# A long-convolution mixer with symmetric products in 40 columns, the Toeplitz matrix as the moving operand, and the row layout kept by shuffles and permutation matmuls

## The chip, the cores and the metric

One core of one Trainium2 chip runs the whole program, in float32 except where the attention of a later stage uses other types. The metric is the device time of one execution in microseconds (us). Three runs of the kernel before gave a median of 6706.47 us (6705.43 to 6711.04).

## The reference, cut to what matters

The program is a chain of four layers on `x` of shape (16, 256, 512): a convolution mixer, a depth mixer, a quantised cross attention and two experts. The change touches only the first one, `x + L0_xattn(ctx, ctx, layernorm(x))`:

```python
def _L0_xattn_ref(k, v, q, ssm_kernel, D, head_dim):     # k = v = ctx, q = layernorm(x), head_dim 8
    B, HD, L = k.shape                                   # 16, 256, 512
    H = HD // head_dim                                   # 32 heads
    kv = jnp.einsum('bhil,bhjl->bijhl', k_, v_)          # all 8 x 8 products of a head's rows
    y = causal convolution of kv with ssm_kernel[h] along l (by FFT, 512 long)
    out = y + kv * D[None, None, None, :, None]
    out = jnp.einsum('bijhl,bhil->bjhl', out, q_)        # weighed with q and summed over i
    return out as (B, HD, L)
```

Because k and v are the same tensor, the product of rows i and j is the product of rows j and i.

## The kernel before, in words

`conv_mixer` works head by head, 32 heads. One head's tile is 128 rows, (batch, row i of 8), by 512 columns l. Per head:

- SP loads the head's rows of x (`x_t`), of the context (`c_t`) and the kernel window (`g_raw`), L148 to L151, and later the residual into `x1` (L160); it stores `x1` and `hid` (L156, L157). Loads of the head two further on wait for the turned q (`q_turned`).
- TensorE turns the context into columns, four 128-column transposes into `ps_c` (L258), and flips the kernel window into `ps_g` (L261), which gives a Toeplitz matrix `g_t`. In `middle` it does the causal convolution as 20 matmuls of 512 columns (L282): the Toeplitz block is the stationary operand, the products `kv` are the moving one. Eight results, one for each quarter of l (`to`) and half of the columns, go through four PSUM banks `ps_y`. Then it turns q of the next head (L270), and in `tail` the result (`mixed`) back into rows (L293).
- ScalarE copies `ps_c` to `cT` (L314), `ps_g` to `g_t` (L316) and the turned q to `qT` (L324), and takes the two square roots (L318, L329).
- GpSimd makes all 64 products of a batch's 8 rows, 1024 columns for each quarter of l (L233, four instructions), and adds `hid` to `x1` (L242).
- VectorE takes mean and variance (L350 to L354), the reciprocal (L358) and normalises (L360), for q in `front` and for the new x in `tail`. In `middle` it weighs each of the eight results with q (L381) and reduces eight columns to one (L388). In `tail` it adds the turned result to the residual (L401) and computes the router's score (L407).

The order is written out by hand in `pipelined`, the same on each engine: `front` of head k+1, `middle` of head k, `tail` of head k-1, and so on. Each engine runs its own instructions strictly in that order, and semaphores tie the engines together. `conv_done` and `conv_used` pass the PSUM banks between TensorE and VectorE; `kv_ready`, `c_kept` and `g_kept` pass the operands. Behind the mixer stands a barrier, and the other stages follow.

## Time and profile before

| | before |
|---|---|
| median of three runs | 6706.47 us |
| the profiled execution: time, span | 6713.05 us, 6711.3 us |
| TensorE matmul busy | 5995.2 us, 89% of the span |
| VectorE, ScalarE, GpSimd busy | 4171.7, 3603.8, 963.5 us |
| TensorE's mean granted clock | 0.945 |
| first and last pass of the mixer's convolution start at | 24.2 and 774.3 us |

### The profile page before, as it was taken

What the parts mean: (1) busy time and instruction counts of PE and PEld (TensorE: products, weight loads), DVE (VectorE), ACT (ScalarE), POOL (GpSimd) and SP (SyncE); (2) the same over time, 40 slices, a digit from 0 to 9 for tenths busy, and PEclk for the clock granted to TensorE, in tenths of its full rate; (3) what the DMA queues carried; (4) which work ended last, traced back from release to release, by engine and by line L of the source; (5) the groups of instructions that cost most, each with busy time, mean ns of one, the idle gap of its engine ahead of it and who ended that gap; (6) DMA issues with size and microseconds to landing.
All of it is one profiled execution on the core that took longest, in us unless ns stands there. A gap on an engine that the chain in (4) does not pass through costs nothing. (4 is left out here: it accounts for less than half of the span.)

```text
span 6711.3 us, 98710 instructions
## 1 busy us (share of the span) xinstructions
PE 5995.2 (89%) x27490; PEld 2194.5 (33%) x27490; DVE 4171.7 (62%) x11082; ACT 3603.8 (54%) x4948; POOL 963.5 (14%) x886
## 2 busy tenths in 40 slices
PE   8888687787867999999999999999999996999999
PEld 3444233333322222223222222222222223444444
DVE  5666533314577888888888888888888873112211
ACT  1000002201105999999998999899998992110110
POOL 3333200000171102110111111110111000000000
PEclk9999898998989999999999999999999998999999
DMA  2222210133233111101110111101110102000000
GB/s 67 67 67 66 76 65 16 39 106 101 55 87 54 22 25 27 23 20 25 26 23 20 26 25 27 22 21 25 25 23 20 24 17 99 25 19 31 25 6 13
DMA packets 327970, 260.17 MB, mean 39 GB/s; under 512 B 224502, under 2 KB 241174, under 8 KB 327336
## 3 DMA queue, kind: packets, MB, share of 16 engines
q1 hardware_dynamic: 327464, 254.19, 15.4%
q8 instruction: 223, 3.65, 0.2%
q14 instruction: 283, 2.32, 0.1%
HBM read 159.12 MB, written 52.02 MB: 31 GB/s over the span
## 5 line engine op out<-in xcount | busy, mean ns | idle before, releaser
L2029 ACT ACTIVATE x_expd<-x_ps_s,x_k_step_h 128x1024 f32<-128x1024 f32 x2048 | 2281.1, 1116 | 22.9 <-PE x_ps_s L1967 11.9
L2102 DVE TENSOR_SCALAR x_levels<-x_expd 128x1024 bf16<-128x1024 f32 x2048 | 1514.6, 741 | 40.8 <-ACT x_expd L2029 32.1
L2090 DVE CUSTOM_DVE_ANT_0 x_larger<-x_ps_side,x_gaps 128x512 bf16<-128x512 f32 x2008 | 1386.2, 690 | 35.1 <-PE x_ps_side L1948 22.5
L2041 ACT ACTIVATE x_gaps<-x_ps_side 128x512 f32<-128x512 f32 x2008 | 1194.7, 595 | 176.4 <-PE x_ps_side L1936 158.8
L1967 PE MATMUL x_ps_s<-x_q_aug,x_k_aug 102*128 102x512 bf16 x4096 | 1094.0, 387 | 54.4 <-ACT x_expd L2029 53.3
L1985 PE MATMUL x_ps_d<-x_expd,x_ones 128*32 128x512 f32 x8208 | 1096.6, 612 | 0.0
L1948 PE MATMUL x_ps_side<-x_k_peak,x_q_peak 96*128 96x512 bf16 x2008 | 800.4, 399 | 76.7 <-DVE x_part_peak L2090 71.4
L1936 PE MATMUL x_ps_side<-x_k_peak,x_q_peak 96*128 96x512 bf16 x2008 | 782.6, 390 | 76.7 <-issue 54.9
L282 PE MATMUL a_ps_y<-a_kv,a_g 128*128 128x512 f32 x1280 | 610.7, 636 | 80.2 <-DVE a_prod L381 79.5
L1948 PEld LDWEIGHTS x_ps_side<-x_k_peak,x_q_peak 96*128 96x128 bf16 x2008 | 194.7, 97 | 1298.5 <-DVE x_part_peak L2090 1218.5
L1967 PEld LDWEIGHTS x_ps_s<-x_q_aug,x_k_aug 102*128 102x128 bf16 x4096 | 394.9, 99 | 604.9 <-ACT x_expd L2029 281.4
L2358 PE MATMUL f_ps_b<-f_b_t,f_inner 128*128 128x512 f32 x1024 | 448.5, 601 | 0.8 <-ACT f_inner L2397 0.8
L2397 ACT ACTIVATE f_inner<-f_ps_a,f_bias_a 128x512 f32<-128x512 f32 x128 | 88.0, 687 | 670.2 <-PE f_ps_a L2347 670.1
L2088 DVE MEMSET x_waited<- 128x1 f32 x2048 | 120.8, 59 | 520.5 <-PE x_ps_side L1948 505.5
L2347 PE MATMUL f_ps_a<-f_hT,f_a_t 128*128 128x512 f32 x1024 | 440.8, 592 | 0.0
L2470 DVE SCALAR_TENSOR_TENSOR f_out<-f_ps_b,f_mask,f_out 128x512 f32<-128x512 f32 x32 | 24.0, 751 | 667.4 <-PE f_ps_b L2358 667.4
L1981 PE MATMUL x_ps_o<-x_levels,x_v_h 128*32 128x512 bf16 x4104 | 416.8, 396 | 0.6 <-DVE x_levels L2102 0.6
L1867 POOL TENSOR_TENSOR x_minus_peak<-x_peak,q_step 128x16 f32<-128x16 f32 x32 | 7.3, 229 | 2826.7 <-DVEq L2096 2826.7
L282 PEld LDWEIGHTS a_ps_y<-a_kv,a_g 128*128 128x128 f32 x1280 | 260.3, 206 | 425.7 <-issue 321.2
L324 ACT ACTIVATE a_qT<-a_ps_q 128x512 f32<-128x512 f32 x32 | 19.2, 599 | 527.9 <-PE a_ps_q L270 527.9
L381 DVE TENSOR_TENSOR a_prod<-a_ps_y,a_qT 128x512 f32<-128x512 f32 x256 | 172.6, 683 | 208.6 <-PE a_ps_y L282 208.4
L1985 PEld LDWEIGHTS x_ps_d<-x_expd,x_ones 128*32 128x32 f32 x8208 | 254.3, 110 | 97.1 <-issue 7.6
(303 smaller groups left out, 5379.0 us busy)
## 6 DMA issues: line engine op xcount, KB each, us to landing
a_x<-in_x SPq DMA_DIRECT2D x64, 256.0 KB, 3.4
x_q_peak<-qT SPq DMA_DIRECT2D x32, 384.0 KB
x_k_aug<-kT SPq DMA_DIRECT2D x32, 384.0 KB
x_exp_sum<-inverses SPq DMA_DIRECT2D x33, 256.0 KB
a_c<-in_ctx SPq DMA_DIRECT2D x32, 256.0 KB, 3.8
a_graw<-kernel_padded SPq DMA_DIRECT2D x32, 256.0 KB, 3.9
base<-a_x SPq DMA_DIRECT2D x32, 256.0 KB, 2.9
hidden<-a_hid SPq DMA_DIRECT2D x32, 256.0 KB, 2.9
```

Of the source, the lines that this page charges most:

```text
L282: m = pe.matmul(ps_y[n % 4][:], g_t[u][:, (to - frm) * P:(to - frm + 1) * P], kv[u][:, frm, half * 512:(half + 1) * 512], start=(frm == 0) ...
L1936: pe.matmul(side_bank(0, g), q_peak[:, tile * P:(tile + 1) * P], k_peak[0:PARTS, (2 * pair + 1) * CHUNK:(2 * pair + 2) * CHUNK], start=Tru ...
L1948: pe.matmul(side_bank(1, g), q_peak[:, tile * P:(tile + 1) * P], k_peak[0:PARTS, 2 * pair * CHUNK:(2 * pair + 1) * CHUNK], start=True, sto ...
L1967: m = pe.matmul(ps_s[n % 2][:, c * CHUNK:(c + 1) * CHUNK], k_aug[:, kt * P:(kt + 1) * P], q_aug[0:AUG, q0:q0 + CHUNK], start=True, stop=True)
L1981: pe.matmul(ps_o[at, :], v_h[:, kt, :], levels[(n + j // 2) % LEVEL_RING][:, cols], start=(kt == 0), stop=(kt == TILES - 1))
L1985: m = pe.matmul(ps_d[at, :], ones[:], expd[(n + j // 2) % RING][:, cols], start=(kt == 0), stop=(kt == TILES - 1))
L2029: act.activation(expd[n % RING][:], ps_s[n % 2][:], ACT.Exp, bias=LN_P_LEVELS, scale=k_step_h[:, kt:kt + 1]).then_inc(exp_ready, 1)
L2041: act.activation(gaps[g % 2][:], bank, ACT.Abs).then_inc(gap_used, 1)
L2090: dve.tensor_tensor_reduce(larger[g % 2][:], bank, gaps[g % 2][:], 0.5, LOWEST, ALU.add, ALU.max, part_peak[:, tile, pair:pair + 1]).then_ ...
L2102: dve.tensor_scalar(levels[n % LEVEL_RING][:], expd[n % RING][:], ROUNDER, ROUNDER, ALU.add, ALU.subtract).then_inc(rounded, 1)
L2347: m = pe.matmul(ps_a[n % 2][:], a_t[e][:, k, f * P:(f + 1) * P], hT[u][:, k, :], start=(k == 0), stop=(k == KT - 1))
L2358: m = pe.matmul(bank[:], inner[e][:, f, r * P:(r + 1) * P], b_t[e][:, f, :], start=(f == 0), stop=(f == FF_BLOCKS - 1))
```

## The change

All 64 products of a head's rows are replaced by five products of the rows with themselves shifted by n = 0 to 4 places (cyclically, within a batch's eight rows), 8 columns for each batch and shift: 40 columns for a batch in place of 64. Shift n holds row i times row i+n; the other order of each pair is the same number. Operands are swapped: the products are now stationary and the Toeplitz matrix moves, so each of five results lies in rows (batch, row) by 512 columns, the layout of x itself. Quarter `frm` of the source adds only to columns from `frm*128` on, so its matmul is 512, 384, 256 or 128 columns long. A result of shift n is weighed twice: "here", with q shuffled by n rows, and added to the row itself by GpSimd; and "away", with q as it stands, for the row n places on, which it reaches by a matmul with a permutation matrix `turn_by[n-1]`. Shift 0 has only "here", shift 4 only "away". q is no longer turned, and there are five PSUM banks for results. Both normalisations go from VectorE to ScalarE, in two instructions each (minus mean, then times the reciprocal). SP's loads wait for the normalised q and the flipped kernel.

```diff
-        kv = [sb(f"a_kv{u}", [P, KT, CONV_COLS]) for u in range(2)]
-        prod = [sb(f"a_prod{n}", [P, MODEL]) for n in range(4)]
+        cT = sb("a_cT", [P, KT * BATCH, SHIFTED])
+        kv = [sb(f"a_kv{u}", [P, SHIFTS, KT * BATCH, CONV_DIM]) for u in range(2)]
+        here = [sb(f"a_here{n}", [P, MODEL]) for n in range(SHIFTS - 1)]
+        away = [[sb(f"a_away{u}_{n}", [P, MODEL]) for n in range(1, SHIFTS)] for u in range(2)]
+        turn_by = [sb(f"a_turn_by{n}", [P, P]) for n in range(1, SHIFTS)]
-        ps_y = [ps(f"a_ps_y{n}", [P, MODEL]) for n in range(4)]
+        ps_y = [ps(f"a_ps_y{n}", [P, MODEL]) for n in range(SHIFTS)]
...
 # SP
-                    sp.wait_ge(q_turned, p * 2 + u + 3)
+                    sp.wait_ge(q_ready, p * 2 + u + 3)
+                    sp.wait_ge(g_turned, p * 2 + u + 3)
                     load(p + 2, u)
...
 # GpSimd, front
-                    pool.wait_ge(conv_used, h * 8 - 4)
+                    pool.wait_ge(conv_done, (h - 1) * SHIFTS)
                 pool.wait_ge(c_kept, h + 2)
-                for k in range(KT):
-                    c3 = cT[:, k, :].rearrange("p (b i) -> p b i", b=BATCH)
-                    m = pool.tensor_tensor(
...
+                for n in range(SHIFTS):
+                    m = pool.tensor_tensor(kv[u][:, n], cT[:, :, 0:CONV_DIM], cT[:, :, n:n + CONV_DIM], ALU.mult)
                 m.then_inc(kv_ready, 1)
+
+            def middle(p, u):
+                h = p * 2 + u
+                pool.wait_ge(residual_loaded[u], p * 16 + 16)
+                for n in range(SHIFTS - 1):
+                    pool.wait_ge(conv_used, h * SHIFTS + SHIFTS + n + 1)
+                    pool.tensor_tensor(x1[u][:], x1[u][:], here[n][:], ALU.add)
+                    done = pool.drain()
+                done.then_inc(here_added, 1)
...
 # TensorE, middle and tail
-                for to in range(KT):
-                    for half in range(2):
-                        n = to * 2 + half
-                        pe.wait_ge(conv_used, h * 8 + n + 1)
-                        for frm in range(to + 1):
-                            m = pe.matmul(ps_y[n % 4][:], g_t[u][:, (to - frm) * P:(to - frm + 1) * P],
-                                          kv[u][:, frm, half * 512:(half + 1) * 512],
-                                          start=(frm == 0), stop=(frm == to))
-                        m.then_inc(conv_done, 1)
-                with_next_q(turn_q, p, u)
+                for n in range(SHIFTS):
+                    pe.wait_ge(conv_used, h * SHIFTS + n + 1)
+                    for frm in range(KT):
+                        m = pe.matmul(ps_y[n][:, frm * P:MODEL],
+                                      kv[u][:, n, frm * BATCH:(frm + 1) * BATCH, :].rearrange("p b i -> p (b i)"),
+                                      g_t[u][:, 0:MODEL - frm * P], start=(frm == 0), stop=(frm == KT - 1))
+                    m.then_inc(conv_done, 1)
...
-                pe.wait_ge(conv_summed, h * 8 + 12)
+                pe.wait_ge(conv_used, h * SHIFTS + 2 * SHIFTS)
                 pe.wait_ge(x1_ready, h + 1)
-                for k in range(KT):
-                    m = pe.transpose(ps_o[:, k, :], mixed[u][:, k, :], ident[:])
-                m.then_inc(mixed_turned, 1)
+                for n in range(SHIFTS - 1):
+                    m = pe.matmul(ps_o[:], turn_by[n][:], away[u][n][:], start=(n == 0), stop=(n == SHIFTS - 2))
+                m.then_inc(away_turned, 1)
...
 # ScalarE
+            def normalize(dst, src, slot, ready, at):
+                act.activation(centred[slot][:], src[:], ACT.Identity, bias=minus_mean[:, slot:slot + 1])
+                act.drain()
+                act.wait_ge(ready, at)
+                return act.activation(dst[:], centred[slot][:], ACT.Copy, scale=rstd[:, slot:slot + 1])
...
             def front(p, u):
                 h = p * 2 + u
+                act.wait_ge(var_ready, h + 1)
+                act.activation(std[:, 0:1], var_eps[:, 0:1], ACT.Sqrt).then_inc(std_ready, 1)
                 act.wait_ge(c_turned, h + 1)
                 act.wait_ge(kv_ready, h)
-                act.activation(cT[:], ps_c[:], ACT.Copy).then_inc(c_kept, 1)
+                rows = ps_c[:].rearrange("p k (b i) -> p (k b) i", i=CONV_DIM)
+                act.activation(cT[:, :, 0:CONV_DIM], rows, ACT.Copy)
+                act.activation(cT[:, :, CONV_DIM:SHIFTED], rows[:, :, 0:SHIFTED - CONV_DIM], ACT.Copy)
+                act.drain().then_inc(c_kept, 1)
...
+                    act.wait_ge(conv_used, h * SHIFTS)
+                normalize(q_t[u], x_t[u], 0, rstd_ready, h + 1).then_inc(q_ready, 1)
...
+                normalize(hid[u], x1[u], 1, x1_rstd_ready, h + 1).then_inc(x1_normed, 1)
...
 # VectorE, middle and tail
+                dve.wait_ge(q_ready, h + 1)
+                for n in range(1, SHIFTS - 1):
+                    mask = [lane // CONV_DIM * CONV_DIM + (lane % CONV_DIM + n) % CONV_DIM for lane in range(32)]
+                    dve.stream_shuffle(q_turned[n - 1][:], q_t[u][:], mask)
+                dve.drain()
+                dve.wait_ge(here_added, h)
+                for n in range(SHIFTS):
+                    dve.wait_ge(conv_done, h * SHIFTS + n + 1)
+                    if n == 0:
+                        dve.tensor_tensor(here[0][:], ps_y[0][:], q_t[u][:], ALU.mult).then_inc(conv_used, 1)
+                        continue
+                    if n < SHIFTS - 1:
+                        dve.tensor_tensor(here[n][:], ps_y[n][:], q_turned[n - 1][:], ALU.mult)
+                    dve.tensor_tensor(away[u][n - 1][:], ps_y[n][:], q_t[u][:], ALU.mult)
+                    dve.drain().then_inc(conv_used, 1)
...
-                dve.wait_ge(mixed_turned, h + 1)
-                dve.wait_ge(residual_loaded[u], p * 16 + 16)
-                dve.tensor_tensor(x1[u][:], x1[u][:], ps_o[:].rearrange("p k l -> p (k l)"), ALU.add).then_inc(x1_ready, 1)
+                dve.wait_ge(away_turned, h + 1)
+                dve.wait_ge(here_added, h + 1)
+                dve.tensor_tensor(x1[u][:], x1[u][:], ps_o[:], ALU.add).then_inc(x1_ready, 1)
...
-                normalize(hid[u], x1[u], 1)
-                dve.drain()
+                dve.reciprocal(rstd[:, 1:2], std[:, 1:2]).then_inc(x1_rstd_ready, 1)
+                dve.wait_ge(x1_normed, h + 1)
```

## Rows read from the trace of the kernel before

**Rows 1.** The page's forty slices of the span: TensorE's busy tenths and granted clock.
```profile
PE   8888687787867999999999999999999996999999
PEclk9999898998989999999999999999999998999999
```

**Rows 2.** Groups of instructions, 0 to 900 us: count, busy us, mean ns, idle before.
```profile
L282 PE MATMUL a_ps_y<-a_kv,a_g 128*128 128x512 f32 x1280 | 610.7, 636 | 80.2 <-DVE a_prod L381 79.5 <-issue 0.7
L233 POOL TENSOR_TENSOR a_kv<-a_cT 128x1024 f32<-128x1024 f32 x128 | 244.0, 1935 | 27.9 <-ACT a_cT L314 27.9
L381 DVE TENSOR_TENSOR a_prod<-a_ps_y,a_qT 128x512 f32<-128x512 f32 x256 | 172.6, 683 | 208.6 <-PE a_ps_y L282 208.4
L388 DVE TENSOR_REDUCE a_mixed<-a_prod 128x64 f32<-128x512 f32 x256 | 169.7, 673 | 0.0
```

**Rows 3.** Instructions in order of time, 381 to 419 us: start, duration, engine, line.
```profile
381.49 1.45 DVE L360 TENSOR_SCALAR a_q<-a_x,a_mean_var,a_rstd 128x512 f32<-128x512 f32 x1
383.60 13.86 PE L282 MATMUL a_ps_y<-a_kv,a_g 128*128 128x512 f32 x28 [2.71 <-DVE a_prod L381]
407.50 13.86 PE L282 MATMUL a_ps_y<-a_kv,a_g 128*128 128x512 f32 x28 [2.72 <-DVE a_prod L381]
...
418.19 0.19 PEld L282 LDWEIGHTS a_ps_y<-a_kv,a_g 128*128 128x128 f32 x1 [0.24 <-issue]
418.62 0.19 PEld L282 LDWEIGHTS a_ps_y<-a_kv,a_g 128*128 128x128 f32 x1 [0.24 <-issue]
```

**Rows 4.** Stretches behind the stall: length, engines' busy time, granted clock, DMA.
```profile
384.50:385.50 1.00, 1.00 (x3) 0.37 (x2) 1.00 (x3) 0.00 (x0) 1.00 (x2) 0.50 0.00 0
387.50:390.00 2.50, 2.50 (x7) 1.07 (x6) 1.28 (x2) 0.00 (x0) 0.90 (x1) 1.00 0.00 0
```

**Rows 5.** In order of time: first and last head's end of convolution, last addition.
```profile
43.12 0.14 PEld L270 LDWEIGHTS a_ps_q<-a_ident,a_q 128*128 128x128 f32 x1 [0.24 <-issue]
...
774.33 0.14 PEld L293 LDWEIGHTS a_ps_o<-a_ident,a_mixed 128*128 128x128 f32 x1 [0.24 <-issue]
...
784.77 1.26 POOL L242 TENSOR_TENSOR a_x<-a_x,a_hid 128x512 f32<-128x512 f32 x1 [2.68 <-DVE a_scores L410]
```

**Rows 6.** In order of time, one head's tail, 399 to 409 us.
```profile
399.29 0.68 DVE L401 TENSOR_TENSOR a_x<-a_x,a_ps_o 128x512 f32<-128x512 f32 x1
400.00 0.69 DVE L350 BATCH_NORM_STATS2 a_stats<-a_x 128x6 f32<-128x512 f32 x1
401.03 0.15 DVE L354 TENSOR_SCALAR a_var_eps<-a_mean_var 128x1 f32<-128x1 f32 x1
401.21 0.20 ACT L329 ACTIVATE a_std<-a_var_eps 128x1 f32<-128x1 f32 x1 [2.69 <-DVE a_var_eps L354]
402.35 0.69 DVE L407 CUSTOM_DVE_ANT_0 a_scored<-a_hid,a_router 128x512 f32<-128x512 f32 x1
403.21 0.15 DVE L410 COPY a_scores<-a_score_col 128x1 f32 x1 [0.16 <-issue]
403.45 1.26 POOL L242 TENSOR_TENSOR a_x<-a_x,a_hid 128x512 f32<-128x512 f32 x1 [15.05 <-DVE a_scores L410]
408.68 0.60 SPq L160 DMA_DIRECT2D a_x<-in_x  x1
```

**Rows 7.** In order of time, a later stage: a two-input VectorE instruction beside GpSimd's.
```profile
1859.60 1.34 POOL L1528 TENSOR_TENSOR q_v_ratio<-values,v_inv_row 128x512 f32<-128x512 f32 x1 [0.15 <-issue]
1859.90 1.59 DVE L1192 TENSOR_TENSOR q_bias_raw<-q_bias_raw,q_bias_part 3x512 f32<-3x512 f32 x1
```

**Rows 8.** Groups of instructions: nearest to the new ones (copy, table load, scaled activation).
```profile
L574 DVE COPY b_x_sel<-c_x_new 128x512 f32 x4 | 1.7, 421 | 0.0
L318 ACT ACT_TABLE_LOAD x1 | 1.3, 1283 | 0.0
L2397 ACT ACTIVATE f_inner<-f_ps_a,f_bias_a 128x512 f32<-128x512 f32 x128 | 88.0, 687 | 670.2 <-PE f_ps_a L2347 670.1
```

**Rows 9.** The page's DMA issues: loads of x, KB each, us to landing.
```profile
a_x<-in_x SPq DMA_DIRECT2D x64, 256.0 KB, 3.4
```

More of the change, by code:

```diff
@@ L21 @@
 CONV_HEADS, CONV_DIM = 32, 8
-PAIRS = CONV_DIM * CONV_DIM
-CONV_COLS = BATCH * PAIRS
 PAD = P - 1
+SHIFTS = CONV_DIM // 2 + 1
+SHIFTED = CONV_DIM + SHIFTS - 1
 def allocators(nc, ctx):
@@ L77, in conv_mixer @@
         g_t = [sb(f"a_g{u}", [P, MODEL]) for u in range(2)]
[L78 to L83 removed]
+        centred = [sb(f"a_centred{n}", [P, MODEL]) for n in range(2)]
+        q_t = [sb(f"a_q{u}", [P, MODEL]) for u in range(2)]
+        q_turned = [sb(f"a_q_turned{n}", [P, MODEL]) for n in range(1, SHIFTS - 1)]
+        cT = sb("a_cT", [P, KT * BATCH, SHIFTED])
[3 more added lines that the diff above has]
+        turn_by = [sb(f"a_turn_by{n}", [P, P]) for n in range(1, SHIFTS)]
         x1 = [sb(f"a_x1_{u}", [P, MODEL]) for u in range(2)]
@@ L188, in _ @@
             sp.wait_ge(scores_stored, 16)
-        def with_next_q(turn, p, u):
-            if u == 0:
-                turn(p, 1)
-            elif not (isinstance(p, int) and p == CONV_HEADS // 2 - 1):
-                turn(p + 1, 0)
         def pipelined(front, middle, tail):
@@ L242, in tail @@
                 pool.tensor_tensor(x1[u][:], x1[u][:], hid[u][:], ALU.add).then_inc(out_ready[u], 1)
-            steps, step, finish = pipelined(front, lambda p, u: None, tail)
+            steps, step, finish = pipelined(front, middle, tail)
             with pool.Fori(0, steps) as p:
@@ L261, in front @@
                 pe.matmul(ps_g[:], flip[:], g_raw[u][:], start=True, stop=True).then_inc(g_turned, 1)
-                if isinstance(p, int) and h == 0:
-                    turn_q(0, 0)
-            def turn_q(p, u):
-                h = p * 2 + u
-                pe.wait_ge(q_kept, h + 1)
-                pe.wait_ge(q_ready, h + 1)
-                for k in range(KT):
-                    m = pe.transpose(ps_q[:, k, :], q_t[:, k * P:(k + 1) * P], ident[:])
-                m.then_inc(q_turned, 1)
             def middle(p, u):
@@ L329, in tail @@
                 act.activation(std[:, 1:2], var_eps[:, 1:2], ACT.Sqrt).then_inc(x1_std_ready, 1)
-            steps, step, finish = pipelined(front, lambda p, u: with_next_q(keep_q, p, u), tail)
+                normalize(hid[u], x1[u], 1, x1_rstd_ready, h + 1).then_inc(x1_normed, 1)
+            steps, step, finish = pipelined(front, lambda p, u: None, tail)
             with act.Fori(0, steps) as p:
@@ L344, in _ @@
                               ALU.add).then_inc(kern_padded, 1)
-            dve.sem_inc(conv_used, 4)
+            dve.sem_inc(conv_used, SHIFTS)
             dve.sem_inc(x1_ready, 1)
-            dve.sem_inc(conv_summed, 4)
+            dve.wait_ge(consts, 4)
+            by_row = "p (b i) -> p b i"
+            for n in range(1, SHIFTS):
+                src = ident[:].rearrange(by_row, i=CONV_DIM)
+                dst = turn_by[n - 1][:].rearrange(by_row, i=CONV_DIM)
+                dve.tensor_copy(dst[:, :, n:], src[:, :, 0:CONV_DIM - n])
+                dve.tensor_copy(dst[:, :, 0:n], src[:, :, CONV_DIM - n:])
+            dve.drain().then_inc(consts, 1)
             def variance(src, slot, ready):
@@ L353, in variance @@
                 dve.drain()
+                dve.tensor_scalar(minus_mean[:, slot:slot + 1], mean_var[:, slot, 0:1], -1.0, None, ALU.mult)
                 dve.tensor_scalar(var_eps[:, slot:slot + 1], mean_var[:, slot, 1:2], LN_EPS, None,
-                                  ALU.add).then_inc(ready, 1)
-            def normalize(dst, src, slot):
-                dve.reciprocal(rstd[:, slot:slot + 1], std[:, slot:slot + 1])
-                dve.drain()
-                return dve.tensor_scalar(dst[:], src[:], mean_var[:, slot, 0:1], rstd[:, slot:slot + 1],
-                                         ALU.subtract, ALU.mult)
+                                  ALU.add)
+                dve.drain().then_inc(ready, 1)
             def front(p, u):
@@ L385, in reduce @@
-                def reduce(n):
-                    to, half = n // 2, n % 2
-                    dve.wait_ge(conv_used, h * 8 + n + 5)
-                    dve.tensor_reduce(mixed[u][:, to, half * 64:half * 64 + 64],
-                                             prod[n % 4][:].rearrange("p (o i) -> p o i", i=CONV_DIM), AX.X, ALU.add).then_inc(conv_summed, 1)
-                for n in range(8):
-                    weigh(n)
-                    if n >= 1:
-                        reduce(n - 1)
```

54 lines of the change are left out of this document (15 added, 39 removed).

## The prediction

> **What bounds the kernel now.** I read the page's forty slices first, then the groups of the first 900 us, then one head of the mixer in order of time, then the granted clock around its one stall. The slices show which part the change can reach: the mixer is the first four and a half slices, with TensorE busy eight or nine tenths and a granted clock under 1.0 [rows 1]. The rest of the span is other functions, behind barriers, which the diff leaves alone. Within the mixer the groups show that TensorE's convolution (1280 passes, 610.7 us) is far ahead of everything else; GpSimd's products (244.0 us) and VectorE's weighing and reducing (172.6 and 169.7 us) come after it [rows 2].
>
> One head, in order of time, is a row of TensorE passes 0.43 us apart [rows 3]. A head needs 20 float32 matmuls of 512 columns, two passes each: 40 x 0.43 = 17.2 us. The three sets of four 128-column transposes cost a quarter pass for each transpose, 3 x 0.43 = 1.3 us, and the flip two passes, 0.86 us: 19.35 us together. The head takes 407.50 - 383.60 = 23.90 us. The rest is one stall of 2.7 us, in which TensorE waits for VectorE to weigh a product: VectorE is still normalising q, 1.45 us long here [rows 3]. Behind the stall the granted clock reads 0.50, which is the 1.2 GHz level, and later 1.00 again [rows 4]. So the 28 passes behind it take 13.86 us instead of 28 x 0.43 = 12.04, another 1.8 us. 19.35 + 2.7 + 1.8 = 23.85, so the head is explained: TensorE's own work, and a stall that is paid nearly twice.
>
> The mean period from the first head's end of convolution to the last one's is (774.33 - 43.12) / 31 = 23.59 us, and the mixer's last addition ends at 784.77 + 1.26 = 786.03 us [rows 5].
>
> **The change, engine by engine, per head.**
>
> TensorE. The 20 matmuls become 5 shifts of 512 + 384 + 256 + 128 columns, which is 2.5 full matmuls or 5 full passes a shift: 25 x 0.43 = 10.75 us. The q transposes go (0.43). The four transposes of the result (0.43) become four 512-column matmuls with permutation matrices, 8 x 0.43 = 3.44. The c transposes and the flip stay, 1.29. Sum 15.48 us at full clock. A pass of only 128 columns has to hide the loading of its weights behind 0.11 us; the transposes do just that now, and the two-pass form is not shown in a row at that width inside the mixer. Bounds: nothing, or 0.1 us for each of the 10 shortest passes, 1 us a head. I take nothing, since the transposes are nearest.
>
> VectorE. Per head eight reductions of 0.67 us and both normalisations go [rows 2, 3]. The eight weighings stay eight, 0.69 us alone and 0.60 behind one another, now four "here" and four "away" products, with a drain behind each shift. New are three shuffles. No row shows one. From below they cost 0.42 us, as a plain 128x512 copy does [rows 8]; from above 0.69, as the full-rate 128x512 instructions [rows 2]; or, if they need the port that GpSimd uses, each also waits for a GpSimd instruction (the rival below). I take 0.69. The Trainium skill, "VectorE: DVE Perf Modes", the perf-mode tier table, gives a shuffle one element per cycle only, about 2400 ns for 2048 elements; an estimate from it for 512 elements is 0.8 us, which would make VectorE's sum 0.3 us longer; no run here shows it yet. The row of a head on VectorE then is:
> - tail: from the addition to the square root 401.21 - 399.29 = 1.92 us now [rows 6], 0.2 more for the negated mean and the drain. The normalisation is two ScalarE instructions with an operand per partition, 0.69 each as in [rows 8], with a drain: 1.65 from the start of the root. Score 0.86 and its copy 0.15 [rows 6]. Sum 4.8.
> - front: 1.03 for the statistics [rows 6], 0.6 for the root and the reciprocal, 0.2 new: 1.85.
> - middle: three shuffles and a drain 2.2, products 0.6 + 3 x 1.37 + 0.77 = 5.5.
> Sum 14.3 us, of which 1.6 is waiting for ScalarE. That is 1.2 under TensorE: VectorE's turns lie beside TensorE's convolution of the next head, which has five banks and so runs a whole head ahead.
>
> ScalarE gets four passes of 0.69 and a copy cut in two: 0.6 now becomes about 1.0. Some 5 us a head, idle otherwise. Its new wait for the weighing of the head before the last stands ahead of the q normalisation only, and is long over. Only one table load for the root is in the mixer now [rows 8], so copy and root don't alternate. Identity is not seen beside the root; bounds 0 and 1.28 for each change. I take 0, since copy is nearest.
>
> GpSimd. Four products of 1024 columns (1.93 each) [rows 2] become five of 512. Bounds: half of 1.93, or all of it, if rows of 8 elements make it dear; I take 1.26, which the two-input addition of the same 512 columns takes [rows 6]. New are four such additions with drains, 5.4. With the last addition 6.3 + 5.4 + 1.3 = 13.0 us, 2.5 under TensorE. The wait for the residual moves from VectorE to GpSimd, and behind it stand that addition of the head before and the next products. The residual's load is issued 408.68 - 404.71 = 4.0 us after the addition that frees the buffer [rows 6], and lands 3.4 later [rows 9]; then 5.4 and 1.3: a loop of 14.1 us, also under TensorE.
>
> SP waits for the flip and q instead of the q transposes. Behind that wait stand stores and residual loads; both events come in the first two thirds of a head, and the loads are needed a head later, so I cost it at nothing; without that cover it is the 4 us of a landing, once. The eight copies that build the permutation matrices run while the first loads are under way.
>
> **The sum.** With TensorE continuous there is no stall to lower its clock, so the period is 15.5, and I add 0.2 for hand-overs: 15.7 us. First convolution near 22 us (it waits for five products instead of four larger ones, the root ahead of them), 10.8 + 1.7 for one head with the early low clock, 12.1 for the second head, which has no tail before it: 46.6. Then 30 periods. Behind the last convolution two permutations' and two tails' worth, 3.4 + 2 x 4.6 + 0.6 + 1.3, some 14 us (now 11.7). So the mixer ends at 60.6 + 30 x 15.7 = 532 us instead of 786: 254 us off. The profiled execution took 6713.05 us, 6.6 over the median of the runs: 6713.05 - 254 - 6.6 = 6452 us. Each 0.1 us of period is 3 us.
>
> **The rivals.**
> - *VectorE becomes the bound.* An instruction with two inputs in SBUF that takes 0.69 alone [rows 6] took 1.59 when it started beside a two-input GpSimd addition: it ended 0.55 after that one, at 1861.49 [rows 7]. So it was held until GpSimd was done. The scoring now meets GpSimd's additions (0.63 on average); if shuffles are held the same way behind the products, that is 0.6 + 1.26 + 1.26. Then 14.3 + 3.8 = 18.1 us, and 60.6 + 543 = 604: 6713 - 182 - 6.6 = 6524. Against it: the weighings, which read PSUM and one SBUF tile, average 0.68 us although GpSimd's products run beside many of them [rows 2]. The Trainium skill, "GPSIMD Engine Reference", Specifications, says that the SBUF interfaces are shared with VectorE and contend with its two-port modes and with two SBUF inputs; by that rule the scoring pays and a one-input shuffle at single rate doesn't. By it the period stays near 15.7, and the trace agrees on the two-input form (0.69 against 1.59 us). Table loads for Identity (three changes at 1.28 on VectorE's path) would come out alike, 18.1.
> - *GpSimd becomes the bound*: products at 1.93 whatever their size, 9.7 + 5.4 + 1.3 + 0.3 = 16.7 us, start some 3 us later: 60.6 + 3 + 501 = 565, so 6713 - 221 - 6.6 = 6485. For it: its rate per element isn't shown for rows of 8.
> - *Short passes wait for weights*: 16.7 us, 6482.
> - *Slower: the clock stays low.* If TensorE stalls at several shifts of each head, because a bank comes free only behind VectorE, which itself waits for GpSimd's additions, it may spend most of its time at the 1.2 GHz level of [rows 4]. Break-even is 60.6 + 30 P = 786, P = 24.2: 8.7 of the 15.5 us doubled. All doubled gives 31 us and 6713 + 205 - 6.6 = 6911. Against it: five banks and a head of lead.
> - *No gain*: if the stall is not the weighing but something that the change keeps (loads, say), TensorE's saving turns into waiting: 6706. The row names the weighing, and the DMA rows show a landing of 3.4 us [rows 9].
>
> **How the numbers follow.** TensorE-bound 0.60 (6435 to 6475, period 15.3 to 16.5 and the start 3 us either way); VectorE held or table loads 0.20 (6475 to 6535); GpSimd or short passes 0.16 (6470 to 6500); no gain 0.01; slower 0.03. The range 6435 to 6530 takes in the bounds of shuffle, product and table. 0.2%, about 13 us, is what a measurement of this kernel can tell from no change. Faster by more 0.96, within 0.01, slower 0.03.
>
> **What would show it.** Right: a period of 15.5 to 16 us between first passes of successive heads; granted clock 1.00 throughout the mixer; VectorE waiting for the permutation's result, not TensorE for a product; no table loads inside the loop; shuffle near 0.69. Wrong: shuffles over 1 us beside GpSimd's products (VectorE bound); TensorE's longest wait ending on GpSimd's product (GpSimd bound); GpSimd waiting for the residual's load; clock rows at 0.50 in every head. The forecast falls if a VectorE head is over 15.5 us, and that step, with a margin of 1.2 us, is the weakest.

## The result, and the profile after

The changed kernel takes 6450.83 us, the median of four runs (6439.83 to 6459.93); the kernel before, run beside it, takes 6705.95 (6695.47 to 6711.04). The ratio is 0.9621, with a 95% interval of 0.9602 to 0.9640. The profiled execution took 6448.81 us with a span of 6447.1. The mixer's last addition ends at 526.31 us of it, against 786.03 before [rows 5], so the mixer gives 259.7 us. The rest of the span, 5920.8 against 5925.3 us, is what it was.

The page's slices of the changed kernel, TensorE's busy tenths and its granted clock, answer to [rows 1]:

```profile
PE   8995978597779999999999999999999987999999
PEclk9997999798999999999999999999999998999999
```

The mixer is now the first 3.3 slices, and in the second and third TensorE is busy nine tenths or more at a clock of nine tenths or more. Finer stretches say it more sharply. The columns here are the stretch, its length, the busy time (and count) of PE, PEld, DVE, ACT and POOL, the granted clock, the DMA share and GB/s:

```profile
100.00:500.00 400.00, 400.00 (x1394) 235.02 (x1393) 290.66 (x723) 114.77 (x233) 298.65 (x259) 1.00 0.34 98
```

TensorE is never idle in 400 us, and its clock reads 1.00, the 2.4 GHz level, throughout. Over 100 to 700 us the same view of the kernel before reads 532.15 of 600 us busy and a clock of 0.93. The stall of [rows 3] and the half clock of [rows 4] are both gone.

The groups of the first 560 us of the changed kernel (count, busy us, mean ns, idle before and what ended it) answer to [rows 2]:

```profile
L275 PE MATMUL a_ps_y<-a_g,a_kv 128*128 128x256 f32 (+3 forms) x1280 | 353.1, 435 | 1.2 <-issue 1.2
...
L231 POOL TENSOR_TENSOR a_kv<-a_cT 128x512 f32<-128x512 f32 x160 | 167.3, 1079 | 55.5 <-ACTq L317 53.9 <-PE a_ps_y L275 1.6
L240 POOL TENSOR_TENSOR a_x<-a_x,a_here 128x512 f32<-128x512 f32 x128 | 162.4, 1269 | 59.3 <-DMA a_x<-in_x 29.8 <-issue 16.5 <-DVEq L391 12.6
L285 PE MATMUL a_ps_o<-a_away,a_turn_by 128*128 128x512 f32 x256 | 115.2, 593 | 0.9 <-DVE a_x L397 0.9
...
L380 DVE STREAM_SHUFFLE a_q_turned<-a_q 128x512 f32<-128x512 f32 x96 | 65.0, 744 | 0.1
...
L403 DVE CUSTOM_DVE_ANT_0 a_scored<-a_hid,a_router 128x512 f32<-128x512 f32 x32 | 23.6, 739 | 39.6 <-ACT a_hid L306 39.6
L397 DVE TENSOR_TENSOR a_x<-a_x,a_ps_o 128x512 f32<-128x512 f32 x32 | 22.0, 688 | 28.3 <-PE a_ps_o L285 28.1 <-issue 0.2
```

The convolution (first row) waited 80.2 us before, of which 79.5 for VectorE; now it waits 1.2. The wait has moved: VectorE's addition (last row) waits for TensorE's permutations, 28.1 us. That is the sign of a kernel bound by TensorE. Instructions of the changed kernel in order of time, from the start, one head in the middle, and the end:

```profile
21.98 13.53 PE L275 MATMUL a_ps_y<-a_g,a_kv 128*128 128x512 f32 x40 [1.23 <-issue]
...
36.64 10.95 PE L275 MATMUL a_ps_y<-a_g,a_kv 128*128 128x512 f32 x40
...
300.52 10.95 PE L275 MATMUL a_ps_y<-a_g,a_kv 128*128 128x512 f32 x40
305.75 0.73 DVE L380 STREAM_SHUFFLE a_q_turned<-a_q 128x512 f32<-128x512 f32 x1
306.38 0.74 DVE L380 STREAM_SHUFFLE a_q_turned<-a_q 128x512 f32<-128x512 f32 x1
306.42 5.23 POOL L231 TENSOR_TENSOR a_kv<-a_cT 128x512 f32<-128x512 f32 x5 [0.96 <-ACTq L317]
307.02 0.76 DVE L380 STREAM_SHUFFLE a_q_turned<-a_q 128x512 f32<-128x512 f32 x1
...
311.31 3.60 PE L285 MATMUL a_ps_o<-a_away,a_turn_by 128*128 128x512 f32 x8
314.75 0.60 PE L262 MATMUL a_ps_c<-a_ident,a_c 128*128 128x128 f32 x4
315.18 1.02 PE L265 MATMUL a_ps_g<-a_graw,a_flip 128*128 128x512 f32 x2
316.04 10.95 PE L275 MATMUL a_ps_y<-a_g,a_kv 128*128 128x512 f32 x40
...
501.02 10.95 PE L275 MATMUL a_ps_y<-a_g,a_kv 128*128 128x512 f32 x40
511.81 3.60 PE L285 MATMUL a_ps_o<-a_away,a_turn_by 128*128 128x512 f32 x8
...
525.05 1.26 POOL L246 TENSOR_TENSOR a_x<-a_x,a_hid 128x512 f32<-128x512 f32 x1 [3.27 <-DVE a_scores L406]
```

A head is read from start to start (a busy time holds the last pass's drain too): convolution 311.31 - 300.52 = 10.79, permutations 3.44, c transposes 0.43, flip 0.86, together 15.52 us. From the second head's convolution to the last one's it is (501.02 - 36.64) / 30 = 15.48 us, a little less, since no transposes and no flip stand ahead of the last convolution.

### The profile page after: what moved, and what is told of

It reads as the page before. It is cut to its first block and busy times, and to the rows that moved or that the text cites. A ratio compares the mean times of both kernels' runs of the same rounds, so it can differ in the third digit from the quotient of the medians.

```text
span 6447.1 us, 98965 instructions
## 1 busy us (share of the span) xinstructions
PE 5805.9 (90%) x27490; PEld 2165.4 (34%) x27490; DVE 4025.4 (62%) x11026; ACT 3680.9 (57%) x5075; POOL 1052.1 (16%) x1046
## 5 line engine op out<-in xcount | busy, mean ns | idle before, releaser
L275 PE MATMUL a_ps_y<-a_g,a_kv 128*128 128x256 f32 (+3 forms) x1280 | 353.1, 435 | 1.2 <-issue 1.2
L2354 PEld LDWEIGHTS f_ps_b<-f_b_t,f_inner 128*128 128x128 f32 x1024 | 196.0, 192 | 245.8 <-issue 244.2
L2343 PEld LDWEIGHTS f_ps_a<-f_hT,f_a_t 128*128 128x128 f32 x1024 | 194.6, 190 | 244.9 <-issue 244.9
L275 PEld LDWEIGHTS a_ps_y<-a_g,a_kv 128*128 128x128 f32 x1280 | 224.4, 192 | 146.0 <-issue 95.4
```

Source lines behind the costliest of these rows:

```text
L275: m = pe.matmul(ps_y[n][:, frm * P:MODEL], kv[u][:, n, frm * BATCH:(frm + 1) * BATCH, :].rearrange("p b i -> p (b i)"), g_t[u][:, 0:MODEL ...
L2343: m = pe.matmul(ps_a[n % 2][:], a_t[e][:, k, f * P:(f + 1) * P], hT[u][:, k, :], start=(k == 0), stop=(k == KT - 1))
L2354: m = pe.matmul(bank[:], inner[e][:, f, r * P:(r + 1) * P], b_t[e][:, f, :], start=(f == 0), stop=(f == FF_BLOCKS - 1))
```

## The experiments

All periods below are read in that way: from the first pass of the second head's convolution to that of the last, over 30. "Rest" is the span less the mixer's end. (The 23.59 us of the prediction is the same kernel read from end to end of the first and last convolutions.) The period takes in the first heads, which start with empty buffers, and the last one. The column "steady" leaves them out: it is the mean distance of GpSimd's last additions, one for each head, from the 8th head to the 28th, (474.94 - 164.57) / 20 = 15.52 us in the changed kernel. The mixer's end also takes in the first convolution, which lasts 13.53 us in the changed kernel and 11.03 in others, so two ends can differ by 2.5 us without any difference in the heads. Mixer's end and rest are of the profiled execution (for both, the fastest of its four); totals are single executions, or the median of as many as the count says.

| kernel | second head, last head | period | steady | mixer's end | rest | total |
|---|---|---|---|---|---|---|
| before | 45.28, 756.57 | 23.71 | 23.89 | 786.03 | 5925.3 | 6705.95 (4) |
| changed | 36.64, 501.02 | 15.48 | 15.52 | 526.31 | 5920.8 | 6450.83 (4) |
| two_turns | 33.40, 487.56 | 15.14 | 15.40 | 515.09 | 5922.5 | 6439.29 |
| six_shuffles | 33.64, 527.21 | 16.45 | 16.67 | 558.04 | 5913.8 | 6473.50 |
| three_banks | 33.93, 579.40 | 18.18 | 18.29 | 606.29 | 5935.3 | 6543.27 |
| two_banks | 33.40, 689.77 | 21.88 | 22.18 | 718.80 | 5932.9 | 6653.38 |
| vector_norm | 34.08, 500.18 | 15.54 | 15.69 | 527.69 | 5919.8 | 6449.34 |
| no_flip | 32.72, 484.94 | 15.07 | 15.11 | 512.91 | 5896.4 | 6411.02 |
| score_later | 36.09, 500.46 | 15.48 | 15.52 | 525.81 | 5923.7 | 6451.16 |
| before_scalar_norm | 42.83, 704.24 | 22.05 | 22.17 | 735.49 | 5920.3 | 6657.48 |
| both | 33.25, 485.40 | 15.07 | 15.25 | 513.67 | 5891.4 | 6415.33 (4) |
| both_free | 33.22, 472.71 | 14.65 | 14.66 | 497.93 | 5925.7 | 6425.38 (5) |
| two_turns_later | 33.46, 476.80 | 14.78 | 14.95 | 504.72 | 5929.9 | 6436.33 |

The theory is that TensorE's own work sets the period and nothing else. The rivals are VectorE's row, a loop through GpSimd and the residual, and the banks of PSUM.

### Less work on TensorE: two_turns

```diff
-                for n in range(SHIFTS - 1):
-                    m = pe.matmul(ps_o[:], turn_by[n][:], away[u][n][:], start=(n == 0), stop=(n == SHIFTS - 2))
+                for n in range(2):
+                    m = pe.matmul(ps_o[:], turn_by[n][:], away[u][n][:], start=(n == 0), stop=(n == 1))
```

> The changed kernel with two of the four permutation matmuls left out in each head (so the output lacks two of the turned products); it takes 1.72 us off TensorE per head (15.5 to 13.8 us) and nothing off any other engine. Theory (TensorE's own passes set the period, VectorE is next at 14.7 us by the trace of the changed kernel): the period falls to 14.6 to 14.9 us, the mixer ends some 24 us earlier, and TensorE then waits about 0.9 us a head. Rival (VectorE and the hand-overs already set the period and TensorE only happens to fill it): the period stays at 15.5 us and the mixer's end moves by the last head alone, under 4 us.

Two permutations are 4 x 0.43 = 1.72 us of TensorE, and the period fell by 0.34, in the steady heads by 0.12 only. So the theory's 14.6 to 14.9 doesn't hold, and the rival's 15.5 is nearer: if TensorE is the bound of the changed kernel, another one lies right under it. The waits of this run, 100 to 450 us (what waits, for what, us in total, times, longest), say where; the second fence is its scoring group:

```profile
PE a_ps_y L275 <- POOL a_kv L231: 29.9, 23, 2.2
...
POOL a_x L240 <- DMA a_x<-in_x: 16.6, 16, 1.7
```

```profile
L403 DVE CUSTOM_DVE_ANT_0 a_scored<-a_hid,a_router 128x512 f32<-128x512 f32 x32 | 36.3, 1136 | 39.7 <-ACT a_hid L306 39.7
```

TensorE now waits for GpSimd's products, 29.9 / 23 = 1.3 us a head; GpSimd waits for the residual; and the scoring, 739 ns on average in the changed kernel, takes 1136 ns. This run alone can't say which of them is the bound.

### More work on VectorE: six_shuffles

```diff
+                for n in range(1, SHIFTS - 1):
+                    mask = [lane // CONV_DIM * CONV_DIM + (lane % CONV_DIM + n) % CONV_DIM for lane in range(32)]
+                    dve.stream_shuffle(spare[n - 1][:], q_t[u][:], mask)
```

> The changed kernel with each of the three shuffles of a head issued a second time, into spare tiles: 3 x 0.63 = 1.9 us more on VectorE per head, nothing on the others. Theory (VectorE's row is 14.7 us, 0.8 under TensorE): the period rises to 16.5 to 16.7 us, the mixer by some 33 us. Rival (VectorE already sets the period): 17.4 us and 58 us. Second rival (VectorE has the whole margin that its idle share suggests): 15.5 us, no change. If shuffles were held by GpSimd's products, the added ones would take over 1 us each instead of 0.63 apart.

Measured 16.45, just under the expected 16.5 to 16.7 (steady 16.67), and the mixer ends 31.7 us later, where 33 was expected. Three shuffles that follow one another 0.64 us apart are 1.92 us; the period rose by 0.97, in the steady heads by 1.15: so VectorE's row had 0.8 to 0.95 us to spare.

### Fewer banks: three_banks and two_banks

```diff
-        ps_y = [ps(f"a_ps_y{n}", [P, MODEL]) for n in range(SHIFTS)]
+        ps_y = [ps(f"a_ps_y{n}", [P, MODEL]) for n in range(3)] * SHIFTS
...
-                    pe.wait_ge(conv_used, h * SHIFTS + n + 1)
+                    last = [m for m in range(SHIFTS) if m % 3 == n % 3][-1]
+                    pe.wait_ge(conv_used, h * SHIFTS + (last + 1 if n < 3 else SHIFTS + n - 3 + 1))
```

(and the same with 2 in place of 3)

> The changed kernel with three PSUM banks for the five results instead of five. Theory (TensorE needs results of a whole head ahead, because VectorE reaches the first of them only 9.5 us after the permutations of the head before: tail 4.85, front 1.85, shuffles 2.1, first product 0.7): the fourth result waits for the first product, a stall of about 1.9 us per head, and the period is 9.5 + 2 x 2.15 + 3.44 = 17.3 us, the mixer some 54 us longer; up to 18.5 us if the stall also lowers the granted clock. Rival (banks don't matter, the gain is only fewer passes and the normalisation that left VectorE): 15.5 us.

> The changed kernel with two PSUM banks for the five results. Theory of the lead: a stall of about 4 us per head, period 9.5 + 3 x 2.15 + 3.44 = 19.5 us at full clock (mixer 120 us longer); if a stall of that length is followed by a granted clock of 0.50, as the 2.7 us stall of the kernel before was, 1.8 us more: 21.3 us (180 us). Rival (banks don't matter): 15.5 us. The granted clock behind the stall tells the two sizes apart.

18.18 us lies within what was expected with the lower clock (17.3 to 18.5); 21.88 is 0.6 over the 21.3 of that expectation and 2.4 over the 19.5 at full clock. With two banks the mixer is 192.5 us longer, which is three quarters of what the change gives. Two stalls of three_banks in order of time, then the granted clock behind the second; after them the same of two_banks:

```profile
315.42 4.58 PE L276 MATMUL a_ps_y<-a_g,a_kv 128*128 128x512 f32 x16 [1.52 <-DVE a_here L387]
...
333.49 6.27 PE L276 MATMUL a_ps_y<-a_g,a_kv 128*128 128x512 f32 x16 [2.29 <-DVE a_here L387]
```

```profile
333.50:340.00 6.50, 6.50 (x17) 3.86 (x18) 3.91 (x7) 0.00 (x0) 5.40 (x6) 0.74 0.58 161
```

```profile
323.11 8.43 PE L276 MATMUL a_ps_y<-a_g,a_kv 128*128 128x512 f32 x24 [3.67 <-DVE a_here L387]
```

```profile
323.00:333.00 10.00, 9.89 (x28) 5.90 (x29) 4.52 (x8) 0.00 (x0) 8.09 (x7) 0.83 0.38 111
```

The same 16 passes take 4.58 us behind a stall of 1.52 and 6.27 behind one of 2.29, where the granted clock averages 0.74. Of the 14 stalls of about 2.3 us in three_banks between 75 and 555 us, 11 are followed by slow passes; of those of 1.5 us none is; in two_banks every stall from 79 to 690 us (3.7 or 4.4 us) is. A stall can be paid twice, as in [rows 3, 4]; the five banks are what keeps TensorE out of this.

### Where the normalising is done: vector_norm and before_scalar_norm

The first puts both normalisations of the changed kernel back on VectorE; the second moves those of the kernel before to ScalarE. Core of both diffs:

```diff
-                dve.reciprocal(rstd[:, 0:1], std[:, 0:1]).then_inc(rstd_ready, 1)
+                normalize(q_t[u], x_t[u], 0).then_inc(q_ready, 1)
...
-                dve.reciprocal(rstd[:, 1:2], std[:, 1:2]).then_inc(x1_rstd_ready, 1)
-                dve.wait_ge(x1_normed, h + 1)
+                normalize(hid[u], x1[u], 1)
+                dve.drain()
```

```diff
-                normalize(q_t, x_t[u], 0).then_inc(q_ready, 1)
+                dve.reciprocal(rstd[:, 0:1], std[:, 0:1]).then_inc(rstd_ready, 1)
...
-                normalize(hid[u], x1[u], 1)
-                dve.drain()
+                dve.reciprocal(rstd[:, 1:2], std[:, 1:2]).then_inc(x1_rstd_ready, 1)
+                dve.wait_ge(x1_normed, h + 1)
```

> The changed kernel with both normalisations (of q and of the hidden state) put back on VectorE as one pass each; everything else as changed. The theory that TensorE alone sets the period: VectorE's row of a head was 14.7 us, loses the two waits for ScalarE (about 1.4 us together) and two subtractions of the mean, and gains two passes of 0.6 us, or 1.3 us where GpSimd holds one: 14.6 to 15.5 us, still under TensorE's 15.5; period 15.5 to 15.6, mixer's end within 5 us of 526. The rival, that moving the normalisations to ScalarE is a part of the gain: VectorE's row passes TensorE's, period 16.0 to 17.5, the mixer's end 15 to 60 us later, and TensorE waits for VectorE's additions behind its four permutation passes.

> The kernel before with only one part of the change: both normalisations moved from VectorE to ScalarE as two passes each, two waits for ScalarE in their place. The theory of the prediction, that the period of 23.6 us before was TensorE's 19.4 us of work, a stall of 2.7 us behind VectorE's tail and the half clock after it: the stall changes by less than 1 us, period 22.5 to 24.3, total -35 to +20 us. The rival, that the normalising on VectorE was what made the stall and so the low clock: the stall goes, period 19.4 to 20, total about -120 us.

In the changed kernel it makes little difference: the mixer ends 1.4 us later. The steady heads take 15.69 us instead of 15.52, as VectorE's row is now just the longer one: its waits for the permutations are gone (18.2 us in 22 waits in the changed kernel, 100 to 450 us). Half of what that costs is made up by a first convolution that was 2.5 us shorter.

In the kernel before the same move is worth 50.5 us of the mixer, more than the first theory's 35 and far from the rival's 120. Its stalls alternate between 1.6 and 2.2 us, where they were 2.7. Three of them, and the granted clock behind the second and the third:

```profile
292.50 12.28 PE L287 MATMUL a_ps_y<-a_kv,a_g 128*128 128x512 f32 x28 [1.59 <-DVE a_prod L391]
...
314.30 12.29 PE L287 MATMUL a_ps_y<-a_kv,a_g 128*128 128x512 f32 x28 [2.19 <-DVE a_prod L391]
...
357.29 13.98 PE L287 MATMUL a_ps_y<-a_kv,a_g 128*128 128x512 f32 x28 [2.19 <-DVE a_prod L391]
```

```profile
314.00:327.00 13.00, 12.70 (x34) 5.95 (x35) 7.95 (x14) 0.62 (x1) 6.03 (x4) 1.00 0.20 61
357.29:371.30 14.01, 14.01 (x30) 6.14 (x31) 7.36 (x12) 0.32 (x1) 5.72 (x4) 0.88 0.18 53
```

Between 100 and 690 us there are 13 stalls of each length. Behind all of the short ones the 28 passes take 12.28 us. Behind the long ones they take 13.90 to 13.98, as in [rows 3], eleven times, and 12.3 twice. So the move takes 0.5 to 1.1 us off each stall, and in 15 of 26 heads the second price of the stall as well. That is what the expectation missed.

Part of the old stall seems not to be VectorE's own work. In the kernel before (groups of 0 to 790 us, then GpSimd's products of the head of [rows 3]):

```profile
L360 DVE TENSOR_SCALAR a_q<-a_x,a_mean_var,a_rstd 128x512 f32<-128x512 f32 x32 | 52.6, 1642 | 2.5
...
L360 DVE TENSOR_SCALAR a_hid<-a_x,a_mean_var,a_rstd 128x512 f32<-128x512 f32 x32 | 17.5, 546 | 2.5
```

```profile
380.77 7.63 POOL L233 TENSOR_TENSOR a_kv<-a_cT 128x1024 f32<-128x1024 f32 x4
```

The same instruction takes 0.55 us for the hidden state, while GpSimd is idle, and 1.45 or 1.88 in turn for q, which starts when GpSimd's first product has just begun. In both heads it ends 2.17 us after the products began: 381.49 + 1.45 - 380.77, and one head on 404.97 + 1.87 - 404.67. So some 0.9 to 1.3 us of each 2.7 us stall look like VectorE held by GpSimd, which the prediction took for the length of the normalising. No run changes this alone. In vector_norm the roles are reversed: q is normalised ahead of the products, in 567 ns, and the hidden state beside GpSimd's additions, in 1031.

### What lies under TensorE: no_flip, score_later, both, both_free, two_turns_later

no_flip has the kernel's window reversed in DRAM, so that no flip matmul is needed, and reads PSUM backwards:

```diff
-                pe.matmul(ps_g[:], flip[:], g_raw[u][:], start=True, stop=True).then_inc(g_turned, 1)
...
+                window = bass.AP(kpad.tensor, (p * 2 + u) * 640 + 1, [[1, P], [1, MODEL]])
+                sp.dma_start(g_t[u][:], window).then_inc(g_loaded[u], 16)
...
-                        m = pe.matmul(ps_y[n][:, frm * P:MODEL],
+                        m = pe.matmul(ps_y[n][:, 0:MODEL - frm * P],
...
-                                      g_t[u][:, 0:MODEL - frm * P], start=(frm == 0), stop=(frm == KT - 1))
+                                      g_t[u][:, frm * P:MODEL], start=(frm == 0), stop=(frm == KT - 1))
...
-                    dve.tensor_tensor(away[u][n - 1][:], ps_y[n][:], q_t[u][:], ALU.mult)
+                    dve.tensor_tensor(away[u][n - 1][:], ps_y[n][:, ::-1], q_t[u][:], ALU.mult)
```

> The changed kernel without the flip matmul (0.86 us of TensorE a head) and ScalarE's copy of its result: the padded kernel rows are stored reversed in DRAM once, the window is loaded as the reversed Toeplitz matrix, the convolution comes out with its columns reversed and VectorE reads PSUM backwards. Same outputs. TensorE's row falls from 15.53 to 14.67 us. The theory that TensorE sets the period and the next bound lies 0.4 us under it: period 15.0 to 15.2, the mixer 10 to 16 us shorter, TensorE waiting 0.3 to 0.5 us a head. If only TensorE counted: 14.67, 26 us shorter. The rival, that VectorE's reads of PSUM backwards are slower than forwards: passes of more than 0.70 us, period over 15.5.

score_later gives VectorE something to do while ScalarE normalises:

```diff
+            def turn(p, u, ahead):
+                tail(p, u)
+                if ahead is not None:
+                    front(*ahead)
+                score(p, u)
```

> The changed kernel with one change of order on VectorE: the next head's variance is computed while ScalarE normalises the hidden state, and the scoring pass comes after it, so that VectorE's waits for ScalarE (about 0.7 us each) lie under work. VectorE's row falls from 14.7 to about 13.5 us. The theory that TensorE sets the period: 15.5 us, the mixer's end within 4 us of 526, and VectorE waits about 1 us longer for the permutation matmuls. The rival, that VectorE's row is what the period follows: 14.7 or less, the mixer 20 us shorter or more.

The kernel both has the two edits together. both_free also breaks the loop through the residual:

```diff
-                pool.tensor_tensor(x1[u][:], x1[u][:], hid[u][:], ALU.add).then_inc(out_ready[u], 1)
+                pool.wait_ge(stored[u], p * 32 + 16)
+                pool.tensor_tensor(base_row[u][:], x1[u][:], hid[u][:], ALU.add).then_inc(out_ready[u], 1)
...
-                store(p, u)
-                sp.wait_ge(stored[u], p * 32 + 32)
+                sp.wait_ge(out_ready[u], p + 1)
                 load_residual(p + 1, u)
+                store(p, u)
```

> The changed kernel without the flip matmul and with the scoring pass behind the next head's variance (the edits of no_flip and score_later together). Same outputs. TensorE's row 14.62 us, VectorE's 13.5. The theory that GpSimd's order closes a loop (last addition of a head 1.27 us, store 4.0, reload of the residual 3.6, four additions 5.9: 14.75 us): period 14.7 to 14.8, the mixer's end 8 to 11 us ahead of no_flip's 512.9, GpSimd waiting for the residual. The rival, that VectorE alone held no_flip at 15.07: period 14.62 and no wait of TensorE for GpSimd's products. In total about 6400 us if what followed the mixer in no_flip (5896 us, against 5921 in the changed kernel) comes again, 6425 if that was one disturbed or lucky execution.

> As the kernel both, and the loop broken: GpSimd's last addition writes a tile of its own, so that the residual is loaded again at once and not behind the store. Same outputs. The loop falls from 14.75 to about 10.8 us; TensorE's row, 14.62, is the only bound left: period 14.6 to 14.65, TensorE without waits, the mixer's end 498 to 501 us. The rival, that a second bound hides at about 15: period as in the kernel both. In total 25 to 50 us less than the changed kernel.

two_turns_later has the edits of two_turns and score_later.

> The changed kernel with two of the four permutation matmuls left out (their products are missing from the output) and the scoring pass behind the next head's variance. TensorE's row 13.76 us, VectorE's about 13.5. If VectorE alone held two_turns at 15.14 us: period 13.8. If the loop of GpSimd's last addition, store, reload and four additions is the next bound: 14.7 to 14.8, with GpSimd waiting for the residual about 1.5 us a head and TensorE for the products.

The four together settle what two_turns left open. With VectorE relieved alone (score_later) the period stays 15.48. With TensorE relieved alone (no_flip) it stops at 15.07 (steady 15.11), inside the expected 15.0 to 15.2; reading PSUM backwards costs nothing (682 to 691 ns a pass, as forwards). With both relieved it is again 15.07 (steady 15.25), so VectorE was not the bound there. Neither expectation of both holds: the loop's 14.75 was short by 0.3 to 0.5, and the rival's 14.62 is not reached. Only when the loop is broken as well does it fall to 14.65 (steady 14.66), TensorE's own 14.62. One turn of the loop in the kernel both, in order of time on GpSimd and SP's queue:

```profile
311.10 1.27 POOL L253 TENSOR_TENSOR a_x<-a_x,a_hid 128x512 f32<-128x512 f32 x1 [0.18 <-issue]
...
312.55 0.62 SPq L161 DMA_DIRECT2D base<-a_x  x1
...
316.33 0.60 SPq L165 DMA_DIRECT2D a_x<-in_x  x1
...
320.22 1.27 POOL L247 TENSOR_TENSOR a_x<-a_x,a_here 128x512 f32<-128x512 f32 x1 [2.66 <-DMA a_x<-in_x]
321.69 1.82 POOL L247 TENSOR_TENSOR a_x<-a_x,a_here 128x512 f32<-128x512 f32 x1 [0.20 <-issue]
...
326.65 1.28 POOL L253 TENSOR_TENSOR a_x<-a_x,a_hid 128x512 f32<-128x512 f32 x1 [0.18 <-issue]
```

The last addition ends at 312.37; the reload is issued 3.96 us later, GpSimd starts on it 3.89 after that, and the four additions take 6.43 until the next last addition starts: with its own 1.27 that is 15.55 us in this turn, where one addition took 1.82 us. The means of the 22 turns between 100 and 460 us are 3.96, 3.83, 6.17 and 1.27, together 15.23: the steady period, 15.25. The waits of the three kernels (100 to 500 us for no_flip, 100 to 460 for the others) show the same wait grow and vanish. no_flip:

```profile
POOL a_x L247 <- DMA a_x<-in_x: 46.6, 24, 2.5
```

both:

```profile
POOL a_x L247 <- DMA a_x<-in_x: 62.4, 24, 2.9
...
PE a_ps_y L280 <- POOL a_kv L238: 5.8, 14, 0.6
```

both_free, where that wait has no row, and VectorE waits for TensorE again:

```profile
DVE a_x L406 <- PE a_ps_o L292: 38.6, 25, 1.6
```

two_turns_later bears it out from the other side: TensorE has 13.76 us of work, VectorE has been relieved, and the period still stops at 14.78 (steady 14.95). The turns there come to 3.98 + 3.56 + 6.13 + 1.27 = 14.94 us, with a shorter landing. The 0.45 us that two_turns has above it (15.40) is what relieving VectorE, whose scoring is held there, takes off.

Two of these kernels are faster than the changed one, by about half a per cent. The ratio to the kernel before is 0.9569 (0.9554 to 0.9585) for both and 0.9580 (0.9565 to 0.9596) for both_free, against 0.9621 (0.9602 to 0.9640). The two can't be told from each other, as their intervals overlap, though the mixer of both_free ends 15.7 us earlier. That comes from the rest of the span, where the source is the same: 5891.4 us in both and 5896.4 in no_flip, but 5913.8 to 5935.3 in all the others. The difference lies in the attention stage. From its first exponential to its last it takes 3381.3 us in no_flip and 3381.9 in both, at a granted clock of 0.98, and 3403 to 3421 in all the others (3407.3 in both_free), at 0.96 to 0.97. Why it is shorter in these two no run shows; it stays open.

## Why the prediction was right, and where a term was off

- *TensorE's sum, 15.48 us, and that it sets the period*: measured 15.48, and 15.52 in a steady head; taking 0.86 us off TensorE gives 14.66 once the bounds under it are out of the way (both_free). The short passes do not wait for weights: 40 passes in 10.79 us, forecast 10.75. The permutations are 3.44, as forecast. The 0.2 us of hand-overs that was added to the period is not there: TensorE is handed from one head to the next without a gap.
- *No stall, so no low clock*: right in the middle (1.00 over 400 us). The fewer banks show that the credit goes to the lead of a whole head, not to the shorter convolution: with two banks the convolution is as short and 192.5 of the 259.7 us are lost. Of the 8.4 us that a steady head gives (23.89 to 15.52), 3.9 are fewer passes on TensorE (19.35 to 15.48) and 4.5 are the stall and the slow passes behind it.
- *What the stall was*: before_scalar_norm confirms that VectorE's row set it (2.7 us to 1.6 or 2.2 when the two normalisations leave), and that it was paid twice (13.86 us to 12.28 for the passes behind the shorter stalls). What the prediction had not seen is that the 1.45 us of normalising are, by the rows shown there, 0.55 of work and 0.9 of waiting beside GpSimd's products.
- *The sum*: convolutions of the first two heads end at 47.43, forecast 46.6; 30 periods are 464.4, forecast 471; the tail 14.5, forecast 14. The mixer ends 5.7 us earlier than forecast (526.31 against 532), nearly all of it the hand-over term. That the total came out at 6450.83 for 6452 owes something to chance: the rest of the span was 4.5 us shorter too, and the 6.6 us that took the profiled execution of before to its median had no counterpart (the changed kernel's profiled execution was 2 us under its own).
- *VectorE, 14.3 us, called the weakest step with 1.2 us to spare*: the step held, but was a little too low. VectorE's waits for the permutations alternate between 1.24 and 0.50 us, so its row is 14.3 in one head and 15.0 in the next; the mean wait is 18.2 / 22 = 0.83, the mean row 14.7, and six_shuffles gives 0.8 to 0.95 to spare. The shuffle, for which 0.69 was taken, is 0.73 to 0.77 long, and 0.64 from start to start. The Trainium skill, "VectorE: DVE Perf Modes", the perf-mode tier table, has one element per cycle. The length lies halfway between the 0.69 and the estimate from that table, 0.8 us; the distance, which VectorE's row pays, is under both.
- *The rival of VectorE held by GpSimd*: the shuffles are not held; the second and third above run while GpSimd multiplies, at 0.74 and 0.76, the first before it, at 0.73. The scoring could be held, and mostly isn't, since it falls between two of GpSimd's additions: 739 ns on average. Where the engines stand otherwise to one another it is held (1136 ns in two_turns, 1029 in no_flip). So is the one-input normalising of float32 on VectorE, in vector_norm (1031 ns for the hidden state against 567 for q) and in the kernel before (1642 ns for q against 546). The Trainium skill, "GPSIMD Engine Reference", Specifications, names just these two kinds, two SBUF inputs and the two-port modes, as what contends. The traces agree, with these numbers; that the normalising ran in a two-port mode they don't show, but unheld it takes 0.55 us where the scoring takes 0.69.
- *GpSimd*: five products take 5.23 us, 1.05 apart, where 6.3 was taken; its rival at 1.93 fell. But the *loop of the residual*, put at 14.1 us, is 14.95 to 15.25 when nothing else is in the way (steady, two_turns_later and both). The terms that were too small are the landing (3.6 to 3.8 on average for 3.4, from issue to GpSimd's start) and the four additions with their drains (6.1 to 6.2 for 5.4). It, and not VectorE, was the nearest bound: 0.3 to 0.6 us under TensorE, not 1.4. The forecast didn't need it, but the prediction named the wrong step as its weakest.
- *ScalarE*: the passes take 0.71 and 0.72 us, forecast 0.69, and only the table load ahead of the loop appears. That part of the change brings next to nothing by itself here (0.17 us a steady head, vector_norm).
- *Slower*: break-even asked for a period of 24.2 us. Even two banks, with stalls of 3.7 and 4.4 us and slower passes behind nearly all of them, stay at 21.88 (steady 22.18).

## What to carry to other kernels

Count one head's work on each engine, and then also each loop that runs through a queue: store, reload, add and store again is a row like an engine's, and here it was the next bound, 0.3 to 0.6 us under TensorE, while every other engine alone had about 0.8 us or more to spare. An edit is worth what its stage lets it be worth: the same move of two normalisations was worth 50 us of the mixer when VectorE's row made TensorE stall, and 0.17 us a head once TensorE was the bound. A stall of the matmul engine can cost more than its own length in passes at the lower clock, so accumulators that let it run a head ahead can be worth more than fewer passes.

## What the runs showed of the hardware that was not expected

- Whether the clock falls behind a stall does not go by the stall's length alone. In before_scalar_norm 13 stalls of 2.19 to 2.21 us were followed by 28 passes in 13.90 to 13.98 us eleven times and in 12.3 twice; in three_banks 14 stalls of 2.27 to 2.35 us were followed by 16 passes in 6.10 to 6.28 us eleven times and in 4.58 three times. Behind the stalls of 1.3 to 1.6 us in these two kernels the passes were never slow.
- GpSimd's product of two views of one tile, rows of 8 elements, takes 1.05 us for 512 columns, its addition of two tiles 1.27.
- An operand read backwards from PSUM costs VectorE nothing: 682 to 691 ns against 684 to 692 forwards.
- The stages behind the mixer, the same instructions in all kernels, took from 5891 to 5935 us; in the two shortest the granted clock of the whole span read 0.957, in the changed kernel 0.954 and in both_free 0.952. Nearly all of the difference lies in the attention stage.
